# Cross-attention block: maxima further ahead, mask inside the score product, TensorE's steps in blocks

## What was changed

- The mask is no longer a product of its own. Queries and keys are spread over 128 partitions in steps of two, so that a product of the scores by query takes 64 rows; odd rows hold ones against zeros, and one of them holds ones against the mask, which is copied there for every quad.
- Scores by key, shifts, turning and value products each run for both halves of a batch in one stretch. The scores by key and the shifts of a batch come one step earlier than its value products, and the exponentials go to one of two buffers.
- Maxima are taken two to three batches ahead of the value products, and the projections are made one to two quads ahead, at other places in the step.
- The copies that spread keys and queries grow from nine to fourteen a quad, and two copies of the mask are added; the buffers to be cleared at the start grow.
- At the start the projections come in another order, twelve idle products go, and two and a half batches of scores by query are formed before the first step. The feed-forward stage stays, but two of its tiles now share memory with the spread keys.

```diff
-        q_round = [sb(f"q_round{p}", [128, NB * S], F32R) for p in range(2)]
+        q_pairs = [sb(f"q_pairs{p}", [128, PAIRS, NB * S], F32R) for p in range(2)]
         q_diag = [sb(f"q_diag{p}", [128, R, NB * S]) for p in range(2)]
-        k_diag = [sb(f"k_diag{p}", [128, R, NB * KV], F32R) for p in range(2)]
+        k_rows = [sb(f"k_rows{p}", [128, PAIRS * R * NB * KV], F32R) for p in range(2)]
+        k_pairs = [k.rearrange("p (u n c) -> p u n c", u=PAIRS, n=R) for k in (k_rows[0][:], k_rows[1][:])]
...
-        task_at = {(0, 0): KP, (0, 1): XT, (1, 0): QP, (2, 0): VP, (3, 0): CT}
-        first_bank_of = {CT: k_bank[0], KP: k_bank[1], VP: k_bank[2], XT: ps_p[:], QP: k_bank[3]}
-        first_tasks = (CT, KP, VP, XT, QP)
+        tasks_at = {0: ((QP, 1),), 1: ((VP, 1),), 2: ((CT, 2),), 3: ((XT, 2), (KP, 2))}
...
+            def spread_mask(q, par):
+                for s in range(2):
+                    sp.dma_start(k_pairs[par][64 * s + 1:64 * s + 2].bitcast(F32).rearrange("p u n c -> p (u n) c"),
+                                 masked_row[:, bass.ds(q, 1), :].to_broadcast([1, PAIRS * R, NB * KV])) \
+                        .then_inc(kdiag_ok[par], 16)
...
             def by_query(b, par, u):
 
-                for r in (2 * u, 2 * u + 1):
-                    rows = slice(32 * r, 32 * r + 32)
-                    pe.matmul(ps_q[:, (r % 2) * 512:(r % 2) * 512 + R * KV], q_round[par][rows, b * S:(b + 1) * S],
-                              k_diag[par][rows, :, b * KV:(b + 1) * KV], start=True, stop=False)
-                for r in (2 * u, 2 * u + 1):
-                    rows = slice(32 * r, 32 * r + NB)
-                    mm = pe.matmul(ps_q[:, (r % 2) * 512:(r % 2) * 512 + R * KV],
-                                   ident_b[rows, 32 * r + b:32 * r + b + 1].to_broadcast([NB, S]),
-                                   masked_quad[par][rows, :].rearrange("p (o k) -> p o k", o=1).to_broadcast([NB, R, KV]),
-                                   start=False, stop=True)
+                for s in range(2):
+                    rows = slice(64 * s, 64 * s + 64)
+                    mm = pe.matmul(ps_q[:, s * 512:s * 512 + R * KV], q_pairs[par][rows, u, b * S:(b + 1) * S],
+                                   k_pairs[par][rows, u, :, b * KV:(b + 1) * KV], start=True, stop=True)
                 mm.then_inc(s_ps, 1)
...
+            by_query_of_next(0, 1)
+            by_query(0, 0, 0)
             pe.wait_ge(ct_ok, 2)
-            warm_up(12)
-            pe.wait_ge(ident_b_ok, 1)
-            pe.wait_ge(mquad_ok, 1)
-            pe.wait_ge(kdiag_ok[0], 16 * R)
-            pe.wait_ge(qdiag_ok[0], 16 * (R + 1))
-            by_query(0, 0, 0)
-            pe.wait_ge(q_ok, 1)
             by_key(0, 0)
             pe.wait_ge(max_ok, 1)
             by_query(0, 0, 1)
+            pe.wait_ge(ident_b_ok, 1)
+            for u in range(PAIRS):
+                pe.wait_ge(max_ok, u + 1)
+                shift(0, u)
+            by_query(1, 0, 0)
+            pe.wait_ge(max_ok, 3)
+            by_query(1, 0, 1)
+            pe.wait_ge(max_ok, 4)
+            by_query(2, 0, 0)
+            pe.wait_ge(xt_ok, 2)
+            prepare(KP, 1, 0, 1, ps_p[:])
...
             def step(k, par, ahead):
                 q = 2 * k + par
                 for b in range(NB):
                     t = NB * q + b
-                    more = b < 3 or ahead
-                    nb, npar = (b + 1, par) if b < 3 else (0, 1 - par)
+                    pars = [(par + (b + n) // NB) % 2 for n in range(4)]
+                    more = [ahead or b + n < NB for n in range(4)]
                     if ahead == 0 and b == 0:
+                        pe.wait_ge(v_ok, QUADS)
                         pe.wait_ge(abs_ok, 2)
                         pe.matmul(ps_p[:, 0:2], ones[:], abs_sum[:], start=True, stop=True).then_inc(abs_ps, 1)
-                    for u in range(PAIRS):
-                        pe.wait_ge(max_ok, PAIRS * t + u + 1)
-                        shift(b, u)
+                    pe.wait_ge(exp_ok, EXP0 + PAIRS * (t + 1))
+                    if more[1]:
+                        by_key((b + 1) % NB, pars[1])
+                        pe.wait_ge(max_ok, PAIRS * (t + 2))
+                        for u in range(PAIRS):
+                            shift(b + 1, u)
                     turn_back(t)
-                    if more:
-                        if b == 3:
-                            pe.wait_ge(mquad_ok, q + 2)
-                            pe.wait_ge(kdiag_ok[npar], 16 * R * (k + par + 1))
-                            pe.wait_ge(qdiag_ok[npar], 16 * (R + 1) * (k + par + 1))
-                        by_query(nb, npar, 0)
-                    next_task(task_at.get((b, 0)), k, par, ahead)
+                    if more[2]:
+                        pe.wait_ge(max_ok, PAIRS * (t + 2) + 1)
+                        by_query((b + 2) % NB, pars[2], 1)
+                    for task, by in tasks_at[b][:1]:
+                        if by <= ahead:
+                            next_task(task, q + by, k + (par + by) // 2, (par + by) % 2)
                     if ahead == 0 and b == 2:
-                        pe.wait_ge(tern_ok, 1)
-                        for c in range(FC):
-                            mm = pe.transpose(ps_p[:, c * 128:(c + 1) * 128], tern[:, 0, c * 128:(c + 1) * 128], ident[:])
-                        mm.then_inc(ternt_ps, 1)
-                    if ahead == 0 and b == 3:
-                        pe.wait_ge(tern_ok, 2)
-                        for c in range(FC):
-                            mm = pe.transpose(down_bank[:, c * 128:(c + 1) * 128], tern[:, 1, c * 128:(c + 1) * 128],
-                                              ident[:])
-                        mm.then_inc(ternt_ps, 1)
-                    pe.wait_ge(exp_ok, EXP0 + PAIRS * t + 1)
+                        pe.wait_ge(max_ok, PAIRS * B)
+                        for n, bank in enumerate((ps_p[:], down_bank)):
+                            pe.wait_ge(tern_ok, n + 1)
+                            for c in range(FC):
+                                mm = pe.transpose(bank[:, c * 128:(c + 1) * 128], tern[:, n, c * 128:(c + 1) * 128],
+                                                  ident[:])
+                            mm.then_inc(ternt_ps, 1)
                     pe.wait_ge(att_ok, t + 1)
                     if b == 0:
                         pe.wait_ge(v_ok, q + 1)
-                    products(b, par, 0)
-                    if more:
-                        pe.wait_ge(max_ok, PAIRS * t + 3)
-                        by_query(nb, npar, 1)
-                    next_task(task_at.get((b, 1)), k, par, ahead)
+                    for u in range(PAIRS):
+                        mm = products(b, par, u)
+                    mm.then_inc(o_ps, 1)
+                    for task, by in tasks_at[b][1:]:
+                        if by <= ahead:
+                            next_task(task, q + by, k + (par + by) // 2, (par + by) % 2)
+                    if more[3]:
+                        if b == 1:
+                            by_query_of_next(pars[3], k + par + 1)
+                        pe.wait_ge(max_ok, PAIRS * (t + 3))
+                        by_query((b + 3) % NB, pars[3], 0)
                     if ahead == 0 and b == 3:
                         pe.wait_ge(ternt_ok, 2)
                         turn_y(0)
-                    pe.wait_ge(exp_ok, EXP0 + PAIRS * t + 2)
-                    if more:
-                        by_key(nb, npar)
-                    products(b, par, 1).then_inc(o_ps, 1)
...
-                    more = b < 3 or ahead
                     finish(t)
-                    if more:
-                        maximum(t + 1, b + 1, 0)
+                    if ahead or b < 2:
+                        maximum(t + 2, b + 2, 1)
                     if b == 1:
                         dve.wait_ge(xb_ok, q + 1)
-                    if ahead == 2 and b == 2:
+                    residual(t)
+                    measure(t)
+                    if ahead == 2 and b == 1:
                         dve.wait_ge(stats_ok, NB * (q + 3))
-                    residual(t)
-                    if more:
-                        maximum(t + 1, b + 1, 1)
-                    measure(t)
-                    if ahead == 2 and b:
-                        if b == 3:
-                            dve.wait_ge(xt_ps, q + 2)
-                        normalise(q + 2, k + 1, par, b - 1)
+                    if ahead or b < 1:
+                        maximum(t + 3, b + 3, 0)
+                    if ahead == 2 and b < 3:
+                        normalise(q + 2, k + 1, par, b)
```

More of the change, by code:

```diff
@@ L65, in flamingo_kernel @@
         exp_bias_quad = [sb(f"exp_bias_quad{p}", [KV, NB]) for p in range(2)]
-        mask_all = sb("mask_all", [128, QUADS, KV], I32)
-        masked = sb("masked", [128, QUADS, KV], BF16)
-        masked_quad = [sb(f"masked_quad{p}", [128, KV], BF16) for p in range(2)]
```

(142 more changed lines are left out.)

23 lines of the change are left out of this document (7 added, 16 removed).

## The computation

```python
def reference(x, ctx, mask, g_xattn, g_ffn, Wq, bq, Wk, bk, Wv, bv, w_up, w_down):
    # x (32, 128, 128), ctx (32, 120, 128), mask (32, 1, 1, 120); 16 heads of 8; d_ff 512; all float32
    Q, K, V = heads(layernorm(x) @ Wq.T + bq), heads(ctx @ Wk.T + bk), heads(ctx @ Wv.T + bv)
    scores = where(mask == 0, -inf, Q @ K^T / sqrt(8))
    x = x + tanh(g_xattn) * merge(softmax(scores) @ V)
    h = gelu(ternary_linear(layernorm(x), w_up))
    return x + tanh(g_ffn) * ternary_linear(h, w_down)
    # ternary_linear: RMS-normalised input times weights rounded to -1, 0, 1
```

## The kernel as it stood

| what | value |
|---|---|
| time, median of 3 runs | 298.67 us (296.04 to 300.54) |
| profiled execution: its own time, span | 300.49 us, 298.5 us |
| TensorE (PE) busy | 257.1 us, 86% |
| VectorE (DVE) busy | 197.2 us, 66% |
| ScalarE (ACT) busy | 156.4 us, 52% |
| GpSimd (POOL) busy | 91.6 us, 31% |
| the chain that ended last | PE 56%, DVE 13%, ACT 12%, issue 8%, POOL 7% |
| PE busy in 120 to 150 us, at full clock | 28.08 of 30.00 us |
| mean granted clock, 25 to 32 us | 0.50 |
| projections' steps in the chain, one quad (120 to 140 us) | values 1.08, context transposes 0.57, keys 1.00, x transposes 0.59, queries 1.07 us |
| one row maximum (128x960), one exponential (120x1024) | 1.16, 1.11 us |
| turned result begins, reciprocal begins, division ends | 131.40, 131.82, 132.41 us |

### Its profile

The page is one execution under the profiler, slowest core; times in us unless marked ns, Lnnn a source line. Parts: engine busy times, 40 slices in busy tenths (PEclk is TensorE's granted clock), DMA queues, the critical chain, the costliest instruction groups (busy, mean ns, idle before and its releaser), DMA issues.

```text
span 298.5 us, 6978 instructions
## 1 busy us (share of the span) xinstructions
PE 257.1 (86%) x2576; PEld 157.0 (53%) x2576; DVE 197.2 (66%) x485; ACT 156.4 (52%) x230; POOL 91.6 (31%) x94
## 2 busy tenths in 40 slices
PE   4779999999999899999999989998895769888864
PEld 3454555445555455544555545555464546666643
DVE  5606156656656665575655656566886999999983
ACT  7321354554555555556455455454369555867640
POOL 4741001100200110110021011090201887777873
PEclk9996599999999999999999999999999797999999
DMA  5433012013004001200400100200000001111112
GB/s 119 79 114 114 33 71 70 2 54 121 2 33 135 3 25 73 74 0 35 136 0 33 70 0 22 77 12 2 0 2 0 2 0 36 35 35 35 35 35 70
DMA packets 18680, 13.41 MB, mean 45 GB/s; under 512 B 2408, under 2 KB 16488, under 8 KB 18664
## 3 DMA queue, kind: packets, MB, share of 16 engines
q1 hardware_dynamic: 18232, 13.00, 14.5%
q10 hardware_dynamic: 432, 0.20, 0.3%
HBM read 4.93 MB, written 2.10 MB: 24 GB/s over the span
## 4 chain that ended last, share of the span: by engine, by line
PE 56%; DVE 13%; ACT 12%; issue 8%; POOL 7%; SPq 1%; ACTq 1%; DMA 1%; DVEq 1%; POOLq 0%
PE ps_k L603 12%; PE ps_k L609 11%; ACT probs L494 8%; PE ps_o L618 8%; PE ps_q L589 6%; DVE pair_sum L973 4%; POOL rms L422 3%; PE ps_q L593 3%; PE ps_p L576 3%; PE ps_p L581 3%; PE ps_p L573 3%; PE ps_o L625 2%; DVE neg_max L803 2%; POOL h_lo L412 2%; DVE xs L1015 2%
## 5 line engine op out<-in xcount | busy, mean ns | idle before, releaser
L803 DVE TENSOR_REDUCE neg_max<-ps_q 128x8 bf16<-128x960 f32 x64 | 74.1, 1158 | 36.9 <-PE ps_q L593 35.4
L494 ACT ACTIVATE probs<-ps_k,exp_bias_quad 120x1024 f32<-120x1024 f32 x64 | 70.7, 1111 | 13.5 <-PE ps_k L609 13.5
L603 PE MATMUL ps_k<-q_diag,k_all 32*120 32x512 f32 x256 | 39.3, 648 | 9.0 <-ACT probs L494 9.0
L618 PEld LDWEIGHTS ps_o<-probs,v_blocks 120*32 120x32 f32 x1024 | 24.6, 110 | 40.3 <-issue 36.5
L618 PE MATMUL ps_o<-probs,v_blocks 120*32 120x128 f32 x1024 | 42.1, 283 | 1.7 <-DVE att L815 1.2
L512 ACT ACTIVATE att_t<-ps_o 128x256 f32<-128x256 f32 x32 | 12.3, 384 | 56.3 <-PE ps_o L618 56.3
L812 DVE RECIPROCAL inv_den<-ps_o 128x16 f32<-128x16 f32 x33 | 8.5, 257 | 47.4 <-PE ps_o L625 47.4
L412 POOL TENSOR_TENSOR h_lo<-act_h,h_hi 128x512 fp32r<-128x512 f32 x24 | 33.9, 1438 | 16.7 <-DVE h_hi L968 16.7
L609 PE MATMUL ps_k<-ident_b,neg_max 128*120 128x128 bf16 x512 | 37.1, 227 | 0.4 <-DVE neg_max L803 0.4
L609 PEld LDWEIGHTS ps_k<-ident_b,neg_max 128*120 128x120 bf16 x512 | 32.5, 138 | 6.9 <-issue 5.8
L589 PE MATMUL ps_q<-k_diag,q_round 32*128 32x480 f32 x128 | 31.5, 487 | 3.5 <-DVE neg_max L803 1.7
(11 more groups left out here) (137 smaller groups left out, 385.6 us busy)
## 6 DMA issues: line engine op xcount, KB each, us to landing
xs<-in_x SPq DMA_DIRECT2D x8, 256.0 KB, 3.5
q_round<-q_all SPq DMA_DIRECT2D x8, 256.0 KB, 2.3
q_diag<-q_all SPq DMA_DIRECT2D x32, 64.0 KB, 1.9
context_in<-in_ctx SPq DMA_DIRECT2D x8, 240.0 KB, 3.8
k_diag<-k_all SPq DMA_DIRECT2D x32, 60.0 KB, 1.9
out<-xs SPq DMA_DIRECT2D x7, 256.0 KB, 2.3
wu_raw<-in_L_ffn_w_up SPq DMA_DIRECT2D x1, 256.0 KB, 3.2
wd_raw<-in_L_ffn_w_down SPq DMA_DIRECT2D x1, 256.0 KB, 3.3
```

Source lines behind the costliest of these rows:

```text
L494: act.activation(probs[:, 2 * u:2 * u + 2].rearrange("p r n s -> p (r n s)"), ps_k[0:KV, u * 1024:(u + 1) * 1024], ACT.Exp, bias=exp_bias_ ...
L603: pe.matmul(k_bank[r][0:KV], k_all[par][rows, b * KV:(b + 1) * KV], q_diag[par][rows, :, b * S:(b + 1) * S], start=True, stop=False)
L618: mm = pe.matmul(ps_o[32 * j:32 * j + 32, u * S:(u + 1) * S], v_blocks[par][:, b, h, :], probs[:, h // R, h % R, :], start=(a == 0), stop= ...
L803: dve.tensor_reduce(neg_max[:, b % 2, 8 * u:8 * u + 8].rearrange("p (r n) -> p r n", r=2), ps_q[:].rearrange("p (r c) -> p r c", r=2)[:, : ...
```

## Measured

The edit cost 7.1% of the run time.

The changed kernel takes 319.18 us (318.46 to 321.01) beside 299.35 us of the kernel before on the same chip: 1.071 times as long (95% interval 1.060 to 1.082). The forecast was 278 us.

The account below looks back on a forecast made before the run. TensorE was taken to set the pace in the attention: a batch falls from 6.24 to about 5.55 us, 0.69 less, 21 us over some 31 batches; 298.7 - 21 + 1 for the start = 278 us, 80% range 270 to 288.

Parts of the forecast that it names:

- Two 64-row products overlap as two 32-row ones do: Attention scores on TensorE: the two 32-row products overlap now, and the same was expected of two 64-row ones.
- The strongest way to the other side: Attention: two 64-row score products no longer overlap, 0.84 us more a batch, about 305 us; slower by over 2% had 0.06.
- The mask's 0.44 us a batch: Attention on TensorE: the mask becomes one more row of the score product, so its own products vanish, 0.44 us less.
- The waits for exponentials go when the steps run as blocks and the maxima further ahead: Attention: most of TensorE's 0.39 us waiting a batch goes, counted as 0.25; both exponentials (2.2 us) run under its other work.
- At the start 1 us net: Start: more filled before the first value products, a larger clearing, TensorE at half clock around 26 to 37 us; 1 us charged.
- The feed-forward stage keeps its time: Feed-forward stage, outside the attention: its time was forecast to stay unchanged.

## Afterwards

### Why the forecast failed

The cause of the miss is a wait for copies that the forecast did not count, and the lower clock behind it. Each quad's projected keys and queries are spread by small copies that one queue issues in turn, about 0.6 us each. In the changed kernel twelve issues (eight key copies, two mask copies, two loads) stand ahead of the six query copies in most quads, and the first scores of the next quad, now formed two to three batches early, need them one batch after the queries are projected. TensorE waited seven times, 24.1 us in all. With only the order of that queue changed (the loads and mask copies behind the query copies, the context loaded a quad earlier) and TensorE waiting for no copy before its next step reads it, the kernel took 281.9 us in place of 319.2, against 299 for the kernel before. It is the turn on the queue that costs: two more copies of 512 B a quad made the changed kernel 327.9 us, and moving the two large loads away alone left it at 307.0.

The Trainium skill, "DMA: Bandwidth & Descriptors", section "Issuing engines are not separate DMA queues", says that issuing from several engines saves only the sequencer's time to initiate a DMA, usually small beside the DMA. Here it was not small: 0.59 us of issue for a query copy of 64 KB beside 2.2 us from its issue to its landing (medians of the changed kernel), and twelve issues stood in a row ahead of the six query copies.

Point by point:

- *Two 64-row products overlap as two 32-row ones do*: right, 0.48 us for the pair before and after. The strongest way to the other side, a pair of 0.84 us and some 305 us in all, did not come about; that the kernel got slower all the same has another cause.
- *The mask's 0.44 us a batch*: half right by itself. In the old order the mask row alone brought 0.22 us a batch, because TensorE then waited longer for the second exponential, 2.1 us a quad in place of 1.3.
- *The waits for exponentials go when the steps run as blocks and the maxima further ahead*: right, and too small in the sum. Without the copies' wait a batch took 5.23 us, all of it TensorE's issue, where 6.24 stood before and 5.55 was forecast. The value products in one stretch are shorter too, 1.01 us for both halves where two halves of 0.57 were counted.
- *At the start 1 us net*: far too small. The first scores by query came at 27.63 us in place of 21.47, behind sixteen copies issued on one queue, and ran at half clock from then to about 42 us; the first value products began at 45.44 us in place of 30.00. Part of these 15.4 us is work moved ahead of them, which the later batches no longer do. With the start rearranged and twelve idle products put back ahead of the first scores the kernel with its copies in order went from 281.9 to 275.2 us.
- *The feed-forward stage keeps its time*: from the last value products to the end it took 76.4 us in place of 72.7 in the profiled executions; why was not tried.
- *The step that failed*: the sum took what TensorE must issue and what VectorE and ScalarE finish under it, and the copies not at all. It put their growth from nine to sixteen a quad at nothing, and did not ask how much earlier the new order of steps needs them; they cost 24.1 us of waits and about 13 us of lower clock. With only the mask row added, the same sixteen copies in the old order cost no wait.
- *The clock*: behind the waits it is not in the sum. Behind six of the seven the clock fell, in one such stretch to a granted 0.61 over 7 us. Idle products of TensorE during the wait gave back 9.4 us (309.8 us), although it stood there 27.6 us in all and not 24.1.

So of the 37.3 us between the changed kernel and the one with its copies in order, seven waits account for 24.1. The rest is the lower clock, by an estimate from the lengths of the quads: a quad less its wait and less the 20.91 us of a quad with the copies in order leaves 2.16, 2.20, 2.26, 2.54, 2.78 and 1.67 us, 13.6 in all; with the waits that makes 37.7.

That the kernel with its copies in order came near 278 us is in part luck, since two other terms were wrong in opposite directions. In its profiled execution the first value products began 14.4 us later than in the kernel before, where 1 us was charged, and the stretch from there to the last ones was 36.6 us shorter (159.2 in place of 195.8), where 21 was forecast. In the changed kernel the waits and the lower clock took that whole gain (196.1 us), and what is left of the slowdown lies in the start and the end.

### What to carry to other kernels

When a change makes an engine work further ahead, list every input of that work with the time at which it is ready, the time at which it is now needed, and what is issued between the two on the same queue. Count small copies by the piece, not by the byte; put those with the nearest deadline first, and let a wait cover only what the next step reads. A stall of TensorE can also cost what the lower clock adds behind it. Look at the start by itself: what is moved ahead of the first step has to be waited for there.

### What the runs showed of the hardware

- A copy of 512 B, of 30 KB or of 64 KB takes about the same turn on SyncE's queue (medians 0.61, 0.59 and 0.59 us), one of 15 KB from one partition to one partition 0.70 us (the mask), and one of 256 KB 0.42 us (the load of x): the turn does not grow with the size.
- At the start of the changed kernel VectorE's normalisation of four tiles took 6.50 us while GpSimd cleared three buffers (18.04 to 23.96 us); for the first quad, between two clearings, it had taken 1.12 us. With the clearing put behind it, it took 1.12 us again. The Trainium skill, "SBUF — State Buffer", section "SBUF: two separate sides", describes a port pair that VectorE and GpSimd share, where, with VectorE in some of its modes, whichever begins first holds the pair for its whole instruction and blocks the other. These numbers agree; no row here shows VectorE's mode.
- Idle products of 128 columns in float32 ran as two each, 0.117 us apiece (26 of them as 52 in 6.07 us).
